# Two sums of a pair of heads on GpSimd instead of one, and the pair loop written out

**Profiler page.** One profiled execution on the slowest core, in us unless ns is written; L12 is line 12 of the kernel. 1 busy time (PEld: TensorE's weight loads), 2 busy tenths in 40 slices (PEclk: granted clock), 3 DMA queues, 4 the chain that ended last, 5 costly groups with the idle time before them and its releaser, 6 DMA issues.

```text
span 1490.1 us, 40084 instructions
## 1 busy us (share of the span) xinstructions
PE 1271.7 (85%) x16312; PEld 764.8 (51%) x16328; DVE 1062.6 (71%) x1701; ACT 891.5 (60%) x1456; POOL 404.9 (27%) x271
## 2 busy tenths in 40 slices
PE   5788887898799999998857899888987999999994
PEld 3433332344477766676535343323454766677763
DVE  4668860535699999996666686633377999999947
ACT  3524457544588888894326344574355888888741
POOL 1599930133122222225100000003311222222321
PEclk9779998999899999999978798999997999999998
DMA  5000000300433222230010000000015322232200
GB/s 176 3 2 2 2 14 19 113 0 15 83 98 70 59 58 58 58 73 30 1 57 26 6 2 1 2 1 29 1 36 100 80 63 58 59 67 62 46 1 29
DMA packets 38354, 61.86 MB, mean 42 GB/s; under 512 B 15952, under 2 KB 25936, under 8 KB 37728
## 3 DMA queue, kind: packets, MB, share of 16 engines
q1 hardware_dynamic: 37952, 58.18, 16.1%
q10 hardware_dynamic: 288, 2.10, 0.3%
HBM read 19.48 MB, written 7.01 MB: 18 GB/s over the span
## 4 chain that ended last, share of the span: by engine, by line
PE 65%; DVE 15%; ACT 9%; issue 6%; DVEq 2%; POOL 1%; DMA 1%; SPq 0%; ACTq 0%; POOLq 0%
PE PS L1866 9%; DVE region L1201 5%; PE PS L1615 5%; PE PS L1851 4%; PE PS L1882 4%; PE PS L1727 4%; PE PS L1679 4%; PE PS L1739 4%; PE PS L1627 3%; PE PS L1922 3%; PE PS L1823 2%; PE PS L1657 2%; PE PS L1826 2%; ACT region L1001 2%; PE PS L1825 2%
## 5 line engine op out<-in xcount | busy, mean ns | idle before, releaser
L785 POOL TENSOR_TENSOR region<-region 128x1024 f32<-128x1024 f32 x64 | 155.5, 2429 | 465.9 <-DVE region L1385 465.9
L885 ACT ACTIVATE region<-PS 128x512 f32<-128x512 f32 x288 | 164.6, 597 | 133.5 <-PE PS L1679 89.4
L1201 DVE TENSOR_REDUCE region<-PS 128x1 f32<-128x512 f32 (+3 forms) x304 | 180.0, 651 | 72.5 <-PE PS L1627 36.4
L1866 PE MATMUL PS<-region 64*64 64x64 f32 x4096 | 137.8, 222 | 0.0
L1866 PEld LDWEIGHTS PS<-region 64*64 64x64 f32 x4096 | 129.1, 135 | 11.4 <-issue 11.4
L1679 PE MATMUL PS<-region 99*128 99x512 bf16 x288 | 113.0, 413 | 24.4 <-ACT region L885 23.5
L1627 PE MATMUL PS<-region 96*128 96x512 bf16 (+3 forms) x384 | 117.0, 357 | 19.4 <-DVE region L1201 16.4
L740 POOL TENSOR_TENSOR coef<-var,power 128x4 f32<-128x4 f32 (+2 forms) x16 | 16.2, 1011 | 369.9 <-DVEq L1119 369.9
L1851 PE MATMUL PS<-ident,region 128*128 128x128 f32 x512 | 86.0, 292 | 20.9 <-POOL region L785 12.4
L1001 ACT ACT_TABLE_LOAD x60 | 77.0, 1283 | 36.1 <-PE PS L1826 35.5
L1015 ACT COPY region<-PS 128x512 f32<-128x512 f32 x128 | 74.6, 583 | 32.0 <-PE PS L1851 32.0
(11 more groups left out here) (249 smaller groups left out, 2745.4 us busy)
## 6 DMA issues: line engine op xcount, KB each, us to landing
region<-region SPq DMA_DIRECT2D x256, 128.0 KB, 2.3
region<-parts_scratch SPq DMA_DIRECT2D x18, 128.0 KB, 2.6
X<-in_L_attn_x_dram SPq DMA_DIRECT2D x2, 1024.0 KB, 5.3
region<-in_L_ffn_factors_dram SPq DMA_DIRECT2D x2, 1024.0 KB, 6.6
out_dram<-X SPq DMA_DIRECT2D x4, 512.0 KB, 2.9
parts_scratch<-region SPq DMA_DIRECT2D x2, 768.0 KB, 4.3
w_in_s<-in_L_attn_W_in_dram SPq DMA_DIRECT2D x1, 1216.0 KB, 7.5
region<-in_L_ffn_W_fc_dram SPq DMA_DIRECT2D x1, 1024.0 KB, 6.0
```

The lines of the kernel that those rows point to most:

```text
L785: nc.gpsimd.tensor_tensor(PB1[:, r], PB1[:, r], PB2, ALU.add).then_inc(s_bb, 1)
L885: nc.scalar.activation(PB[:, u % (2 * G0), :], PS[:, 2 + u % 2, :], ACT.Exp).then_inc(s_p, 1)
L1201: nc.vector.reduce_max(MB[:, h:h + nh, k0 // 4], src, AX).then_inc(s_smu, 1)
L1866: last = mm(PS[q, 2 + half, (i % 4) * P + 64 * c:(i % 4) * P + 64 * c + 64], PB1[q, r, t], PC1[q, r, t], start=True, stop=True, tile_posit ...
```

**Old kernel.**

| | before |
|---|---|
| median of 3 runs | 1492.38 us |
| span of the profiled execution | 1490.1 us |
| TensorE busy (matmul) | 1271.7 us, 85% |
| VectorE busy | 1062.6 us, 71% |
| ScalarE busy | 891.5 us, 60% |
| POOL (GpSimd) busy | 404.9 us, 27% |
| busy between 600 and 636 us | PE 33.70, DVE 33.64, ACT 31.10, POOL 9.80 us |
| four products, L1378, L1379, L1382, L1385 | 64 each, mean 1275 to 1276 ns |
| sum of C on VectorE, L1390 | 64, mean 1402 ns; 1199 to 2100 ns |
| sum of B on POOL, L785 | 64, mean 2429 ns; 2351 to 4397 ns |
| issue, share of the chain that ended last | 6% |

**Reference program.**

```python
def _L1_attn_ref(x, W_in, W_out, dt_bias, A_log, D_param, B_bias, C_bias, rope_freqs, norm_w):
    # D_MODEL 256, D_STATE 64, D_INNER 512, N_HEADS 64, HEAD_DIM 8
...
    def _rope(v, phi):
        v1, v2 = (v[..., 0::2], v[..., 1::2])
        c, s = (jnp.cos(phi), jnp.sin(phi))
        r1 = v1 * c - v2 * s
        r2 = v1 * s + v2 * c
        return jnp.stack([r1, r2], axis=-1).reshape(v.shape)
...
    Bh = jnp.repeat(_rms(Braw), HEADS_PER_GROUP, axis=2) + B_bias
    Ch = jnp.repeat(_rms(Craw), HEADS_PER_GROUP, axis=2) + C_bias
    phi = jnp.cumsum(dt, axis=1)[..., None] * rope_freqs
    Bh = _rope(Bh, phi)
    Ch = _rope(Ch, phi)
    xh = xs.reshape(Bsz, T, N_HEADS, HEAD_DIM)
    u = xh * dt[..., None]
    def step(h, inp):
        a_t, u_t, b_t, c_t = inp
        h = a_t[..., None, None] * h + u_t[..., None] * b_t[:, :, None, :]
        y = jnp.einsum('bhpn,bhn->bhp', h, c_t)
        return (h, y)
...
    y = SSD_SCALE * ys + D_param[None, None, :, None] * xh
```

**Patch.** The sum of C's products moves from VectorE to POOL, behind that of B. POOL's sum of B now waits for a semaphore that VectorE raises behind the second product of B (before, behind the second product of C). The loops over groups of four pairs on POOL, ScalarE, VectorE and TensorE become Python loops, so that their turns are written out as instructions.

```diff
@@ pool
-                        pool.wait_ge(s_pm, at(b, n))
+                        pool.wait_ge(s_pb, at(b, n))
                         nc.gpsimd.tensor_tensor(PB1[:, r], PB1[:, r], PB2, ALU.add).then_inc(s_bb, 1)
+                        pool.wait_ge(s_pm, at(b, n))
+                        nc.gpsimd.tensor_tensor(PC1[:, r], PC1[:, r], PC2, ALU.add).then_inc(s_bc, 1)
...
-                with pool.Fori(1, LAST) as it:
+                for it in range(1, LAST):
                     slots(it)
@@ act, dve and pe: the same change of the loop
...
@@ dve, products(n, k)
-                    nc.vector.scalar_tensor_tensor(PB2, XV[:, 1], g(1), T2[:, k % 2], ALU.add, ALU.mult)
+                    nc.vector.scalar_tensor_tensor(PB2, XV[:, 1], g(1), T2[:, k % 2], ALU.add, ALU.mult).then_inc(s_pb, 1)
...
-                def rotated_c(n, k):
-
-                    dve.wait_ge(s_pm, at(b, n))
-                    nc.vector.tensor_tensor(PC1[:, k % 2], PC1[:, k % 2], PC2, ALU.add).then_inc(s_bc, 1)
...
-                        rotated_c(n, k)
```

More of the change, by code:

```diff
@@ L450, in build @@
         s_t2 = [sem("swapped_loaded_0"), sem("swapped_loaded_1")]
+        s_pb = sem("b_products_ready")
         s_pm = sem("products_ready")
@@ L782, in slots @@
                         n, r = it * 4 + k, k % 2
+                        pool.wait_ge(s_pb, at(b, n))
+                        nc.gpsimd.tensor_tensor(PB1[:, r], PB1[:, r], PB2, ALU.add).then_inc(s_bb, 1)
                         pool.wait_ge(s_pm, at(b, n))
-                        nc.gpsimd.tensor_tensor(PB1[:, r], PB1[:, r], PB2, ALU.add).then_inc(s_bb, 1)
+                        nc.gpsimd.tensor_tensor(PC1[:, r], PC1[:, r], PC2, ALU.add).then_inc(s_bc, 1)
                 slots(0)
-                with pool.Fori(1, LAST) as it:
+                for it in range(1, LAST):
                     slots(it)
@@ L1078, in _ @@
                 slots(0, True, False)
-                with act.Fori(1, LAST) as it:
+                for it in range(1, LAST):
                     slots(it, False, False)
@@ L1427, in slots @@
                             add_carried(n - 3)
-                        rotated_c(n, k)
                 slots(0, True, False)
-                with dve.Fori(1, LAST) as it:
+                for it in range(1, LAST):
                     slots(it, False, False)
@@ L1964, in _ @@
                 pe.wait_ge(s_mv, (b + 1) * 9 * 16)
-                with pe.Fori(1, LAST) as it:
+                for it in range(1, LAST):
                     slots(it, False, False)
```

**After the run.** Change in run time: +2.1%.

The changed kernel takes 1525.35 us, the median of 4 runs (1524.97 to 1527.66); the kernel before, timed beside it, 1493.99 us. The ratio is 1.0214 with a 95% interval of 1.0186 to 1.0242: 31.4 us slower.

A forecast was written before the change was run, and what follows sets the result against it. Bound: mutual exclusion of VectorE's products and POOL's sums, 4 x 1.19 + 2 x 2.37 = 9.50 us, with handing over 9.58 against 8.90 a pair; 1492 + 43 = 1535 us. Likeliest 1533 us, range 1488 to 1552.

The forecast's parts named there:

- The main cause: Pair loop: VectorE's products and POOL's sums, each with two SBUF operands, exclude each other; 9.50 us a pair after, 8.3 before.
- The forecast's loss of 43 us: Pair loop: 9.58 us a pair against 8.90 before, 0.68 more, making 43 us by 64 pairs.
- The size of a pair: Pair loop after the change: 9.50 us of excluded time and about 0.08 us of handing over, 9.58 us.
- the forecast's 9.50 of work: Excluded time per pair after the change: 4 x 1.19 + 2 x 2.37 = 9.50 us, in whatever order they alternate.
- The loops written out bring nothing: Pair loops as Python loops: save TensorE's issue gaps, which lie beside the exclusion bound and bring nothing.
- The way to the other side: Pair loop: scalar-operand products don't exclude POOL, its sums hide, TensorE sets 8.5 us a pair: 1467 us; chance of faster 0.17.

**Why the prediction was right, and where it was off.**

The forecast was 1533 us (1488 to 1552), slower with a chance of 0.76; the kernel went from 1493.99 to 1525.35 us.

**The main cause, as forecast.** VectorE's products and POOL's sums, both reading two operands from SBUF, shut each other out, and a second sum on POOL makes their joint time longer than TensorE's (9.33 us a pair in the changed kernel, against 8.61 us where TensorE sets the pace). In the trace of the changed kernel the product during which POOL sums B lasts 3.38 us instead of 1.28, and ends 1.08 us after POOL. With POOL writing constants instead, busy for even longer and in the same place, that product fell back to 1.28 us and the kernel to 1480.92 us, against 1525.35 us with the sums. The Trainium skill (SBUF — State Buffer, "Who interferes with whom") says that a VectorE instruction with two SBUF inputs contends with a GpSimd instruction that reads SBUF and not with one that only writes it; the 3.38 us and the 1.28 us agree with both halves.

**The move alone costs more than the change shows.** With the loops written out and the sum of C left on VectorE the kernel took 1481.46 us, 13 us less than the kernel before. The move then costs 44 us on top of it (1525.35 less 1481.46). Put on the loops as they were, it cost 38 us (1532.51 less 1494.57). The forecast's loss of 43 us lies close to this 44 by luck: it was the difference between a pair taken too long and a pair of 8.90 us that still held the waits of the hardware loop.

**The size of a pair was taken too large.** The forecast set 9.58 us for every pair, from four products of 1.19 us and two sums of 2.37 us in turn and 0.08 us of handing over. Measured are 9.23 and 9.44 us by turns, 9.33 on average. A product that has waited for POOL needs only 1.08 us behind it, and a sum that has waited for VectorE 2.22 us: the beginning of the one that waits is hidden. The trace before the change already showed both remainders (1.07 us for an addition behind POOL, 2.20 us for POOL's sum behind two additions), and the forecast's sum took the full 1.19 and 2.37 us all the same. In every second pair VectorE has 0.8 us more of work that reads PSUM, POOL's sum of C fits beside it in full, and then VectorE's own sequence (9.44 us, one product of it held up) is the bound, not the full taking of turns. That is 0.25 us a pair, or 16 us of 64 pairs too much. Against it stood that the steady 8.90 and 9.33 us leave out the ends: the rows of the whole loop, 289.5 against 305.1 us in each of two batch rows, give 31 us, where 0.43 us for 64 pairs would give 28. With both sums on POOL and the loops kept, a pair took 9.49 us on average; that it is near the forecast's 9.50 of work is luck too, as it is the mean of pairs of 9.2 us and of 9.55 and 9.98 us, the longer ones with pauses in them.

**"The loops written out bring nothing" was wrong, in reason and in amount.** The prediction named TensorE's issue gaps as what they save, and thought that hidden. With the loops alone written out, TensorE's gaps of 0.42 us a pair stayed. What went is a wait: in the hardware loop 24 of the sine's table loads (1.28 us each) come behind ScalarE's wait for the phases, and TensorE sat idle for the sines 24 times, 22.3 us in all; written out, none does and it never did. Without the second sum this is worth 13 us. With both sums on POOL the gain is another one and smaller: the loops take 305.1 us a row written out and 309 to 310 us not, though the intervals of the whole times (1525.35 and 1532.51 us) overlap. There VectorE sets the pace, and the hardware loop gives it issue gaps of its own (0.19 us in 24 pairs, 0.27 to 0.39 us in 10) that are gone when the loop is written out; by the pace of four pairs (37.96 against 37.31 us) they are worth 4 us a row.

**The way to the other side, priced at 1467 us, had TensorE's pair too short.** This was the case that products and sums don't shut each other out, with TensorE setting 8.5 us a pair. With the loops alone written out, and with POOL writing constants in place of the sums, a pair took 8.61 us, and both kernels ended at 1481 us.

**What to carry to other kernels.**

Before moving elementwise work from VectorE to POOL, where both read two operands from SBUF, add up what excludes each other (here 4 products and 2 sums, 9.14 us a pair as measured) and hold it against the engine that sets the pace (8.61 us), as if the two were one engine. What ran beside it here is VectorE's work that reads PSUM, and POOL's writes of constants. The sign of it in this profile was an instruction whose duration went from 1.28 to 3.38 us without a wait in front of it. And before a combined change is judged, run its parts alone: here a gain of 13 us lay inside a loss of 44.

**What was unexpected of the hardware.**

**Who gets in between is not settled.** Before, in the first pair of each batch row, POOL's sum was issued while the first of two VectorE additions ran, and both additions went through ahead of it: issued at 404.04 us, it lasted 4.40 us, to 2.20 us behind the end of the second addition at 406.24. In the changed kernel POOL's sum of B was likewise issued 0.15 us after the third product had started, and got in ahead of the fourth. The rows do not tell what makes the difference; a kernel should not count on either order.

**The one that waits is charged, not the one that is let in.** POOL's sum of C ran its plain 2.37 us, and the product that met it took 1.88 us. The third product ran its plain 1.27 us, and POOL's sum of B, issued into it, took 3.34 us; the fourth product, issued into that sum, took 3.38 us.
